# Recommender cross network with MLP on one core: twelve tiles of the last dot product on VectorE and four on TensorE

### What is the reference?

```python
emb = emb_tables[jnp.arange(NT)[None, :], categorical_input]     # B = 1024 rows, 26 tables x 90
x = jnp.concatenate([emb.reshape(B, -1), numerical_input], 1)    # D = 2353
h = _bn(jax.nn.relu(x @ w1.T + b1), g1, be1)                     # 1024 wide
h = _bn(jax.nn.relu(h @ w2.T + b2), g2, be2)                     # 512 wide
h = h @ w3.T + b3                                                # 256 wide
xc = x
for i in range(3):
    s = xc @ cross_alphas[i]
    xc = xc * s[:, None] + cross_bias[i] + xc
z = _bn(jnp.concatenate([xc, h], axis=1), bn_g, bn_b)
return jax.nn.sigmoid(z @ wf.T + bf)
```

### Which lines change?

`HELD` goes from 6 to 4. With it `READS` becomes 12 and `BACK` becomes 2: tiles 10 and 11 are stored as they are and not turned, VectorE reads out 12 tiles, TensorE takes 4. The two loads of turned tiles behind the second layer are gone.

```diff
-    HELD = 6
+    HELD = 4
     READS = TILES - HELD
     BACK = HELD - 2
...
             for i in range(3, READS):
                 sp.wait_ge(s_xa, i - 2)
                 x_in(i)
-
-            sp.wait_ge(s_acc2, M2 * N2)
-            for i in range(2, BACK):
-                turned_in(i)
             sp.wait_ge(s_zo, 1)
```

### Where does the old version spend its time?

The page is one execution under the profiler, slowest core; times in us unless marked ns, Lnnn a source line. Parts: engine busy times, 40 slices in busy tenths (PEclk is TensorE's granted clock), DMA queues, the critical chain, the costliest instruction groups (busy, mean ns, idle before and its releaser), DMA issues.

```text
span 716.0 us, 21639 instructions
## 1 busy us (share of the span) xinstructions
PE 646.4 (90%) x9452; PEld 582.4 (81%) x9452; DVE 474.7 (66%) x1370; ACT 306.7 (43%) x494; POOL 418.7 (58%) x437
## 2 busy tenths in 40 slices
PE   0059699997999999999999999999999999899998
PEld 0049599997999999999999999999999955454468
DVE  5879244757484765858496575749466788879670
ACT  0076455143534642553464345345433535434340
POOL 5777777777777777777777777777720003124100
PEclk9999799999999999999999999999999999999995
DMA  8963445544553535355335454646320376358400
GB/s 313 407 142 38 105 69 106 129 48 75 98 134 42 136 42 134 44 132 131 43 71 107 70 110 68 137 40 140 38 50 3 149 294 254 139 190 304 187 2 1
DMA packets 25630, 84.51 MB, mean 118 GB/s; under 512 B 9904, under 2 KB 10304, under 8 KB 21184
## 3 DMA queue, kind: packets, MB, share of 16 engines
q0 software_dynamic: 13312, 19.20, 24.5%
q1 hardware_dynamic: 12224, 63.94, 22.8%
HBM read 57.68 MB, written 25.42 MB: 116 GB/s over the span
## 4 chain that ended last, share of the span: by engine, by line
PE 79%; DVE 11%; POOL 3%; ACT 3%; issue 2%; DMA 1%; SPq 0%; DVEq 0%
PE acc L1133 18%; PE acc L1134 18%; PE acc L1135 18%; PE tp L1164 5%; PE yb L1209 4%; POOL nat L406 3%; PE tiny L1401 2%; DVE xT_sb L715 2%; PE tp L1133 2%; PE tp L1134 2%; PE tp L1135 2%; ACT xT_sb L439 2%; PE side L1172 1%; PE side L1171 1%; PE side L1140 1%
## 5 line engine op out<-in xcount | busy, mean ns | idle before, releaser
L406 POOL DMA_INDIRECT nat<-table,index x416 | 393.5, 946 | 131.1 <-issue 126.2
L1133 PE MATMUL acc<-xT_sb,arena 128*128 128x128 f16 x2304 | 405.4, 220 | 3.6 <-DVE xT_sb L715 3.6
L1134 PE MATMUL acc<-xT_sb,arena 128*128 128x128 f16 x2304 | 405.3, 220 | 0.0
L1135 PE MATMUL acc<-xT_sb,arena 128*128 128x128 f16 x2304 | 405.3, 220 | 0.0
L1133 PEld LDWEIGHTS acc<-xT_sb,arena 128*128 128x128 f16 x2304 | 228.1, 99 | 4.4 <-DVE arena L723 4.4
L1134 PEld LDWEIGHTS acc<-xT_sb,arena 128*128 128x128 f16 x2304 | 226.5, 98 | 1.5
L1135 PEld LDWEIGHTS acc<-xT_sb,arena 128*128 128x128 f16 x2304 | 226.4, 98 | 0.0
L451 ACT ACTIVATE arena<-acc,vec_sb,iv_h 128x128 f32<-128x128 f32 x128 | 57.7, 457 | 181.9 <-PE acc L1221 181.4
L785 DVE SCALAR_TENSOR_TENSOR yb<-spread,vec_sb,yb 128x256 f32<-128x256 f32 x304 | 126.8, 482 | 7.1 <-PE yb L1209 5.5
L414 POOL TENSOR_TENSOR arena<-arena 128x512 f16<-128x512 f32 x16 | 24.5, 1528 | 129.9 <-ACT arena L586 129.9
L439 ACT ACTIVATE xT_sb<-tp,sc_x 128x512 f16<-128x512 f32 (+1 forms) x77 | 49.6, 665 | 84.2 <-DVEq L708 59.7
(11 more groups left out here) (275 smaller groups left out, 880.0 us busy)
## 6 DMA issues: line engine op xcount, KB each, us to landing
x_spill<-nat SPq DMA_DIRECT2D x10, 1176.5 KB, 6.9
arena<-w1t SPq DMA_DIRECT2D x4, 2048.0 KB, 17.6
h_spill<-arena SPq DMA_DIRECT2D x16, 512.0 KB, 3.4
nat<-table,index POOLq DMA_INDIRECT x416
arena<-h_spill SPq DMA_DIRECT2D x3, 2048.0 KB, 8.4
xt_spill<-xT_sb SPq DMA_DIRECT2D x4, 1216.0 KB, 5.6
nat<-xt_spill SPq DMA_DIRECT2D x4, 1216.0 KB, 6.6
w_raw<-x_spill SPq DMA_DIRECT2D x4, 1176.5 KB, 5.8
```

The costliest lines, as they stand in the source:

```text
L406: nc.gpsimd.indirect_dma_start(nat[:, s, f * E:(f + 1) * E], None, table_rows, bass.IndirectOffsetOnAxis(ap=index[:, t, f:f + 1], axis=0), ...
L1133: mm(out, w(0), x(0), start=first, stop=False)
L1134: mm(out, w(0), x(1), start=False, stop=False)
L1135: return mm(out, w(1), x(0), start=False, stop=last)
```

### What were the times without the change?

| quantity | value |
|---|---|
| time, median of 3 runs (lowest, highest) | 716.42 us (715.09, 719.2) |
| the profiled execution: own time, span | 717.76 us, 716.0 us |
| granted TensorE clock, mean; from 698 us on | 0.972; 0.50 |
| busy: PE, DVE, ACT, POOL | 90%, 66%, 43%, 58% |
| dense third-layer products end, held products begin (PE) | 692.83 us |
| held products, 6 tiles (PE) | 692.83 to 698.81 us |
| load of one stored tile (`w_raw<-x_spill`), issue to landing, median | 5.8 us |

### Did it help?

Run time stayed within half a per cent, up by 0.24%.

| quantity | before | after |
|---|---|---|
| time, median of 15 runs each (lowest, highest) | 717.76 us (715.09, 720.28) | 719.88 us (718.07, 721.75) |
| ratio after / before, 95% interval | | 1.0024 [1.0013, 1.0036] |
| profiled execution: time, span | 717.76 us, 716.0 us | 719.27 us, 717.3 us |
| first held product on TensorE | 692.83 us | 692.81 us |
| **tail**: from there to the end of the span | 23.2 us | 24.5 us |

The kernel is a little slower, by 0.13 to 0.36%, that is 0.9 to 2.6 us. In the two traces the work up to the end of the dense third-layer products takes the same time, to 0.02 us; the spans differ by 1.3 us, and all of it lies in the last 25 us.

The account below looks back on a forecast made before the run. After the dense products the end was taken to hang on TensorE's held products and VectorE's last sum: TensorE, ready at 696.7, waits for VectorE's sum near 699.9, about +1.3 us, giving 717.7 us, within 715.0 to 720.0.

Parts of the forecast that it names:

- What bounds the end: After layer two: TensorE's dense products run unpaused until 692.83 us; then held products, a sum needing VectorE's last constants, 64 products.
- What TensorE saves: Behind the dense products: two held tiles fewer save about 2 us; at full clock four tiles are done near 696.7.
- What VectorE adds: In third-layer statistics: two more reads, 3.15 us each with statistics, move VectorE's last sum 2.2 us back, to near 699.9.
- The sum: At the end: TensorE's last sum of 0.43 us starts near 700.1, not 698.81; the end moves by about +1.3 us.
- The thin margin of the twelfth load: Third layer: load issued at 684.4, there at about 690.5, just before VectorE asks at 691.1; could add 1 us.
- The removed transfers: At 671 us: two transfers go away, for which nothing visible waits.
- The clock: At the end: granted clock falls near 696.7, some 4 us after dense products; last products keep 13.67 us.
- The way to the other side: Final 64 products: a third of them at the upper clock brings back about 2.3 us, ending near 715.4 us.

### Why the prediction held

The tail is the time from the first held product to the end of the span, 23.2 us before and 24.5 us after. The main cause of the measured outcome (1.0024 [1.0013, 1.0036]) is VectorE: the two added reads delay the statistics of the third layer, and with them VectorE's last sum (`fin_part`), by 2.1 us. TensorE, whose held products had come last before, is done with them 2 us earlier and now waits 3.2 us for that sum. With these two reads added to the old kernel and nothing else changed, the tail was 24.5 us, as in the changed kernel; with the same two reads of the changed kernel moved behind the last sum, it was 22.3 us.

- **What bounds the end.** The forecast was that TensorE's dense products run on whatever VectorE does, and that the end hangs on the later of two things: TensorE's held products and VectorE's last sum. It held: the dense products end at 692.8 us in both traces, with TensorE busy without a break from 681 us on, and the later one changes from TensorE (698.8) to VectorE (699.85).
- **What TensorE saves.** About 2 us were forecast, with the tiles done near 696.7. They were done at 696.75. In the old kernel, leaving out two tiles' products alone moved the start of TensorE's last sum by only 0.8 us, since VectorE's sum comes 1.1 us after them; the rest of the 2 us could not reach the end.
- **What VectorE adds.** The forecast took 3.15 us for a read with its statistics and put the last sum's end near 699.9 us, 2.2 us later. Measured were 3.12 us and 699.85, 2.1 us later. The 2.7 us that VectorE had spent waiting for ScalarE in this stretch absorbed one read: with one of the two reads moved late the tail was the same 22.3 us as with both. With four early reads added and not two (14 tiles on VectorE), the tail grew by another 5.1 us.
- **The sum.** The forecast was +1.3 us, with TensorE's last sum starting near 700.1. The tail grew by 1.3 us and that sum started at 699.99. Two small errors cancel here: the forecast had the sum start 0.11 us too late after the change, and 0.14 us too late before it (it counted from 698.81, where the sum's part in the chain begins; in TensorE's timeline the sum starts at 698.67). The measured difference is 699.99 - 698.67 = 1.32 us. The timed ratio allows 0.9 to 2.6 us; whether anything beyond the 1.3 us of the trace is real, for example a cost of storing the two tiles the other way ahead of the tail, isn't settled.
- **The thin margin of the twelfth load.** The risk was that it would land after VectorE wanted it, for up to 1 us. The forecast put the landing near 690.5 us; its own terms, 684.4 and 5.8, give 690.2. In the trace the load was issued at 684.33 us and took 5.0 us, so it was there at 689.3, 1.7 us before the read at 691.07, and no idle time stands ahead of that read. The margin was wider than feared.
- **The removed transfers.** Nothing was forecast from them, and nothing shows: from VectorE's last read in the second layer to its first in the third 21.9 us pass in both traces, and from there to the end of the dense products 11.1 us.
- **The clock.** The forecast kept 13.67 us at the lower level for the last 64 products, and it was 13.67 us. The fall to that level, forecast near 696.7 us, came near 697.6, still ahead of those products. The way to the other side, part of those products at the upper level, did not occur in the changed kernel, where they start at 700.55. It did show in the old kernel with two tiles' products left out: there the last sum started 5.04 us after the dense products, the clock fell about 5.5 us after them, and 0.44 us came back. With one or both added reads moved late the sum also started 5.0 us after the dense products, but the clock had fallen by then and nothing came back. The changed kernel starts the sum 7.2 us after them, later than any of the falls seen, so it moves away from this gain, not towards it.

The absolute time came out above the single figure named (717.7 us) mostly because the kernel before measured 717.76 us over 15 runs, where the three runs known at the time gave 716.42. That is 1.3 of the 2.2 us. With 719.88 us it lies only 0.1 us inside the upper end of the range, so what is well confirmed is the difference of 1.3 us in the tail, not the absolute figure.

### What carries over to other kernels?

When work moves from the engine that ends last to another, look for the join of the two and compare both arrival times: here TensorE could give only 0.8 us of its 2, because it then waited 1.1 us for VectorE's sum. Idle time on the receiving engine is spent first and is free, one read in 2.7 us; beyond it each read costs in full (5.1 us for two more). If the moved work isn't needed until later than the statistics around it, put it behind them: the same reads, placed under the 13.67 us of last products, cost nothing that was seen.

### What did the runs show of the hardware?

The clock did not fall at a fixed time after the dense products. It can be worked out from the mean clock of the 2 us window in which it fell: 0.89, for example, is 78% of the window at 1.00 and the rest at 0.50. By this the fall from 2.4 to 1.2 GHz came 3.8 us after the end of the dense products in the kernel before (0.66 in 696 to 698) and 4.8 after the change, 4.9 with both reads late, 3.9 with one read late, 5.2 with two reads added alone, 5.5 with two tiles left out and 4.8 with 14 tiles on VectorE. In between TensorE ran only one- and two-column products, in six of the seven with an idle time of 1.1 us or more behind them; none of that held the upper level. What TensorE did in between doesn't explain the scatter: in three of these traces (both reads late, one read late, two tiles left out) it ran the same four tiles after the dense products, then waited 1.1 us, and yet the clock fell 4.9, 3.9 and 5.5 us after them. The windows of the first two:

```profile
698.00:700.00 2.00, 0.90 (x24) 0.84 (x21) 1.65 (x9) 0.73 (x2) 0.00 (x0) 0.88 0.00 0
694.00:696.00 2.00, 1.61 (x65) 1.52 (x61) 1.30 (x8) 1.69 (x3) 0.00 (x0) 0.88 0.03 8
```

The Trainium skill, "TensorE: Matmul & The Clock Gate", Part 1 on the HAM clock gate, says of the rise of the clock that the gate's view of activity is free-running and doesn't reset when the kernel starts, so that the point of the change varies from run to run, by 0.5 us either way; it gives no scatter for the fall. These traces agree in kind, for the fall, though theirs is wider: 1.7 us over seven traces. No kernel was traced twice here, so that it is phase alone isn't shown. A few last products at full clock are not worth planning on.

VectorE's reads of one tile took 2.6 us in the third layer and the tail but up to 3.55 us in the second layer, where GpSimd was at work. VectorE (first fence) and GpSimd (second fence) in the kernel after:

```profile
647.19 2.60 DVE L978 CUSTOM_DVE_ANT_0 w_raw<-w_raw,nat 128x2353 f32<-128x2353 f32 x1
...
650.31 2.96 DVE L978 CUSTOM_DVE_ANT_0 nat<-nat 128x2353 f32<-128x2353 f32 x1
```

```profile
647.44 3.36 POOL L410 TENSOR_TENSOR arena<-arena 128x512 f16<-128x512 f32 x1 [3.30 <-ACT arena L582]
```

The same subtraction on GpSimd took 1.16 us at 600.63 us in the kernel before. Here it began 0.25 us after a read of VectorE's, took 3.36 us and ended 1.0 us after the read; the read that followed on VectorE took 2.96 us. The Trainium skill, "SBUF — State Buffer", section "Who interferes with whom", says that a VectorE instruction with both inputs in SBUF contends with a GpSimd instruction that reads SBUF. These rows agree, though no run here took either engine's work away to prove it. From the first third-layer read (681.7 us) to the end GpSimd had no work, and every read there took 2.6 us; the forecast took its price from that stretch and not from the second layer.
